# Last node step of each graph layer: its sums read from the staging tile instead of through DRAM

### What does this kernel compute?

```python
def _rgcn_layer(x, edge_index, edge_type, edge_attr, basis, att, root, bias):
    weight = jnp.einsum('rb,bio->rio', att, basis)
    H = jnp.einsum('ni,rio->nro', x, weight)
    # edges, plus one loop edge of the last type for each node
    msg = H[src, et] * ea[:, None]
    summ = jax.ops.segment_sum(msg, dst, num_segments=n)
    cnt = jax.ops.segment_sum(jnp.ones_like(ea), dst, num_segments=n)
    return summ / cnt[:, None] + x @ root + bias

h_out = _rgcn_layer(h, edge_index, edge_type, edge_attr, basis1, att1, root1, bias1)
h = jax.nn.relu(_layer_norm(h + h_out, ln1_g, ln1_b))
h_out = _rgcn_layer(h, edge_index, edge_type, edge_attr, basis2, att2, root2, bias2)
h = jax.nn.relu(_layer_norm(h + h_out, ln2_g, ln2_b))
```

### What does the change do?

For the last node step of each layer (k = 48) ScalarE no longer stores the staging tile to DRAM, SyncE's program no longer waits for that store nor loads the tile back, and TensorE takes the staging tile itself as the stationary operand. TensorE's wait is now for ScalarE's last copy of the layer (`staged` at `NW` = 196). The other 48 steps are as they were.

```diff
@@ products(k), TensorE
-                            e.wait_ge(sums_in[j], 16 * (k // 2 + 1))
+                            if k < NT - 1:
+                                of = sums[j]
+                                e.wait_ge(sums_in[j], 16 * (k // 2 + 1))
+                            else:
+                                of = stage[k % 2][:, :, :, :, :].rearrange("p c b q w -> p c b (q w)")
+                                e.wait_ge(staged, NW)
                             for b in range(BASES):
                                 for c in range(2):
-                                    m = nc.tensor.matmul(psX[:, 0:D], sums[j][:, c, b, :], basis[:, c, b, :], start=False, stop=(b == BASES - 1 and c == 1))
+                                    m = nc.tensor.matmul(psX[:, 0:D], of[:, c, b, :], basis[:, c, b, :], start=False, stop=(b == BASES - 1 and c == 1))
                             m.then_inc(done, 1)
@@ ScalarE
-                            if k == PER - 1:
+                            if k == PER - 1 and n < NT - 1:
                                 e.dma_start(sums_d[n], stage[n % 2][:, :, :, :, :].rearrange("p c b k w -> p (c b k w)")).then_inc(kept[n % 2], 16)
@@ load(k), SyncE
-                            e.wait_ge(kept[j], 16 * (k // 2 + 1))
+                            if k < NT - 1:
+                                e.wait_ge(kept[j], 16 * (k // 2 + 1))
...
-                            e.dma_start(sums[j][:, :, :, :].rearrange("p c b w -> p (c b w)"), sums_d[k]).then_inc(sums_in[j], 16)
+                            if k < NT - 1:
+                                e.dma_start(sums[j][:, :, :, :].rearrange("p c b w -> p (c b w)"), sums_d[k]).then_inc(sums_in[j], 16)
```

### Where does the old version spend its time?

One profiled execution on the slowest core, in us unless ns is written; L12 is line 12 of the kernel. 1 busy time (PEld: TensorE's weight loads), 2 busy tenths in 40 slices (PEclk: granted clock), 3 DMA queues, 4 the chain that ended last, 5 costly groups with the idle time before them and its releaser, 6 DMA issues. The chain is left out here.

```text
span 4430.1 us, 65579 instructions
## 1 busy us (share of the span) xinstructions
PE 3890.8 (88%) x18755; PEld 3213.9 (73%) x18755; DVE 2430.5 (55%) x5810; ACT 773.0 (17%) x1369; POOL 3145.4 (71%) x3148
## 2 busy tenths in 40 slices
PE   3889999999999799999999999938888999999620
PEld 2678888888888678888888888826666788888510
DVE  6854555555455456555665566535653166545358
ACT  0122222111100022222111100002212222222200
POOL 2477777777777477777777777737777777777740
PEclk8999999999999899999999999969999999999855
DMA  6356665555555466666555555451111122212265
GB/s 216 102 188 215 212 203 198 192 188 184 177 167 159 130 204 210 211 212 199 189 189 192 172 181 166 143 123 32 32 32 42 32 61 77 51 42 59 51 236 191
DMA packets 282223, 648.88 MB, mean 146 GB/s; under 512 B 77507, under 2 KB 171492, under 8 KB 256653
## 3 DMA queue, kind: packets, MB, share of 16 engines
q0 software_dynamic: 126928, 270.11, 22.3%
q1 hardware_dynamic: 121761, 231.67, 15.6%
q10 hardware_dynamic: 33196, 142.92, 8.3%
HBM read 466.14 MB, written 186.31 MB: 147 GB/s over the span
## 5 line engine op out<-in xcount | busy, mean ns | idle before, releaser
L926 POOL DMA_INDIRECT e_got<-h_d,src_t x1960 | 1981.6, 1011 | 599.5 <-issue 430.3
L1017 PE MATMUL e_psA<-e_by_node,e_got 128*128 128x256 f32 x7840 | 1771.0, 382 | 62.5 <-SPq L1114 57.2
L1017 PEld LDWEIGHTS e_psA<-e_by_node,e_got 128*128 128x128 f32 x7840 | 1476.8, 191 | 271.2 <-issue 79.5
L1503 POOL DMA_INDIRECT rec<-gat_table,srt x896 | 926.9, 1034 | 305.5 <-issue 272.8
L876 DVE SCALAR_TENSOR_TENSOR e_by_node<-iota_row,rel_t,coef 128x256 f32<-128x256 f32 x1960 | 899.1, 482 | 347.4 <-PE e_psA L1017 333.8
L986 PE MATMUL e_psX<-basis,e_sums 128*128 128x256 f32 x3136 | 698.0, 381 | 16.2 <-DMA e_sums<-sums_d 16.2
L986 PEld LDWEIGHTS e_psX<-basis,e_sums 128*128 128x128 f32 x3136 | 599.2, 191 | 141.3 <-issue 46.1
L1053 ACT ACTIVATE e_stage<-e_psA 128x512 f32<-128x512 f32 x392 | 234.0, 597 | 2239.5 <-PE e_psA L1017 2239.5
L814 DVE TENSOR_TENSOR e_rooted_rows<-e_psX,e_bias 128x256 f32<-128x256 f32 x98 | 41.6, 425 | 800.6 <-PE e_psX L986 800.6
L1582 PE MATMUL f_psU<-f_xT,f_w 128*128 128x256 f32 (+1 forms) x1600 | 390.1, 387 | 28.2 <-ACT f_xT L1650 26.0
L1597 PE MATMUL f_psY<-f_w,f_hid 128*128 128x256 f32 x1568 | 392.4, 393 | 0.0
(11 more groups left out here) (379 smaller groups left out, 2761.6 us busy)
## 6 DMA issues: line engine op xcount, KB each, us to landing
sums_d<-e_stage ACTq DMA_DIRECT2D x98, 1024.0 KB
e_sums<-sums_d SPq DMA_DIRECT2D x98, 1024.0 KB
e_got<-h_d,src_t POOLq DMA_INDIRECT x1960, 2.9
y_d<-f_y ACTq DMA_DIRECT2D x24, 1024.0 KB
o_y<-y_d SPq DMA_DIRECT2D x45, 512.0 KB, 6.5
rec<-gat_table,srt POOLq DMA_INDIRECT x896
e_own<-h_d SPq DMA_DIRECT2D x98, 128.0 KB
run_d<-rec SPq DMA_DIRECT2D x16, 768.0 KB
```

The source lines that it names most:

```text
L926: e.indirect_dma_start(out=got[:, j, :], out_offset=None, in_=h_d[l][:, :], in_offset=bass.IndirectOffsetOnAxis(ap=src_t[:, s:s + 1], axis ...
L1017: m = nc.tensor.matmul(psA[:, bass.ds(places[s % 4] + c * (CELL // 2), CELL // 2)], got[:, j, c * P:(c + 1) * P], by_node[s % MADE][:, :, ...
L1503: e.indirect_dma_start(out=rec[:, n, 0:REC], out_offset=None, in_=gat_table[:, :], in_offset=bass.IndirectOffsetOnAxis(ap=srt[:, n, 0:1], ...
```

### How fast was the old version?

| what | value |
|---|---|
| time, median of 3 runs (lowest to highest) | 4431.38 us (4431.14 to 4434.73) |
| the profiled execution: its time / its span | 4431.77 us / 4430.1 us |
| TensorE matmul busy | 3890.8 us, 88% |
| GpSimd busy | 3145.4 us, 71% |
| VectorE busy | 2430.5 us, 55% |
| mean granted clock of TensorE | 0.949 of full speed |
| products with the bases, L986 | 3136 matmuls, 698.0 us |
| DMA moved | 648.88 MB, of it 98 stores and 98 loads of the sums, 1024 KB each |

### What did the forecast say?

Bound by a chain at each layer's end, where TensorE waits for the last sums to go to DRAM and back, not by an engine. 10.3 + 11.1 = 21.4 us less gives 4410.0 us, range 4403.5 to 4416.5.

### Faster or slower?

Change in run time: -0.46%.

The changed kernel takes 4412.06 us, the median of 5 runs (4407.50 to 4418.08), against 4431.38 us of before, also 5 runs (4430.24 to 4434.73): 19.3 us less by the medians. The ratio, new time over old, is 0.9954, with a 95% interval of 0.9942 to 0.9965, that is between 15.5 and 25.7 us less. The prediction said 4410.0 us.

The account below looks back on a forecast made before the run.

Parts of the forecast that it names:

- TensorE's pause: Ahead of each layer's last products: idle for the sums' DRAM round trip, 7.27 us in layer 1, 8.90 in layer 2, goes.
- the slowness of the products with the basis matrices: Last products of each layer: 10.10 us in layer 1, 9.23 us in layer 2, would take 7.07 us without the pause.
- 10.3 us in layer 1: End of layer 1: gain of 7.27 us idle time plus 3.03 us from faster products.
- 11.1 us in layer 2: End of layer 2: gain from 8.90 us idle time plus products of 9.23 us falling to 7.07 us.
- the rest moves up: Rest of each layer's tail (normalizing, last store, barrier): moves earlier unchanged, with no gain or loss of its own.
- VectorE's wait of 11.64 us in layer 2: End of layer 2, for the `x_new` stores behind SyncE's wait: runs in parallel, adds nothing, doesn't hold back the gain.
- the low clock at the start of layer 2: Start of layer 2, granted clock 0.67: a shorter disturbance ahead may shift that low stretch, give or take some 3 us.
- a low clock that reaches into the next stages: Stages behind the tails: takes back all 21 us and more, about 4434 us; no chance of its own given.

### Why was the prediction right?

The prediction was that the last node step of each layer stands in a chain with nothing beside it, that reading the staging tile takes TensorE's pause and the slowness of the products with the basis matrices behind it out of that chain, that this gives 10.3 us in layer 1 and 11.1 us in layer 2, and that the rest moves up: 4410.0 us, range 4403.5 to 4416.5. Measured were 4412.06 us against 4431.38 us, ratio 0.9954 (0.9942 to 0.9965), and when the same two kernels were run again 4403.86 us against 4432.64 us, ratio 0.9944 (0.9927 to 0.9960). That the first median came within 2.1 us of the forecast is in part luck, as the second, 6.1 us below it, shows; what the ends of the two layers gave is not.

- **The main cause is that TensorE no longer waits for its own sums to go to DRAM and back.** From ScalarE's last copy to VectorE's first use of the last products it took 20.09 us in layer 1 and 21.35 us in layer 2; now 9.63 and 10.13 us, 21.68 us less in these two tails where 21.4 us were forecast. The pauses ahead of the products, 7.27 and 8.90 us, are gone altogether. With the tile read on chip but the store, SyncE's wait and the load kept, the kernel took 4412.89 us against 4431.54 us, ratio 0.9961 (0.9946 to 0.9975), so the 4 MB less of traffic is not the gain.
- **The products behind the pause were slow because TensorE's clock had fallen, as forecast.** They took 10.10 and 9.23 us and take 7.07 us now. With the pause kept but filled with matmuls that nothing reads they took 7.17 and 7.07 us and the kernel 4426.33 us against 4431.54 us: about 5 of the 21.7 us. The granted clock over these products was 0.71 and 0.77, between the levels of 1.2 and 2.4 GHz, against 1.00 in the changed kernel and with the pause filled. The Trainium skill, in "TensorE: Matmul & The Clock Gate", section "HAM oscillation — how this bites in real kernels", describes a wait for a DMA that makes TensorE start its next matmuls at the low clock; here the trace agrees, 10.10 us in place of 7.07 us, at a granted clock of 0.71, behind 7.27 us of idle time.
- **VectorE's wait of 11.64 us in layer 2 for the stores of `x_new`, the new node rows that SyncE's program stores, was rightly left out of the sum, but it is the next in line.** It ran beside TensorE's pause. With the last load issued by ScalarE, so that SyncE's stores wait for nothing, and the round trip through DRAM kept, the wait was gone and the kernel took 4428.17 us against 4431.54 us, ratio 0.9998 (0.9987 to 1.0010). With the tile read on chip and SyncE's wait kept, however, that wait became the end of the chain in layer 2: 13.86 us in place of 10.13 us. The change takes both away, which is why the forecast held; 3.7 us of it hang on the second part.
- **The rest moved up unchanged, as forecast.** From VectorE's sum of layer 2 to the first gather of the third stage it is 39.20 us before and 39.09 us after. The pause between the layers also stays, and the clock at the start of layer 2 with it: 0.65 in the 20 us that answer to the 0.67 of before.
- **What was not seen is a wait of GpSimd in the third stage, ahead of a scatter.** The doubts that the prediction put a size on were the low clock at the start of layer 2, some 3 us, and a low clock that reaches into the next stages and takes back all 21 us. The profiled execution lost 1.97 us between the two tails and 9.24 us in the third stage, where GpSimd waits for positions that VectorE works out from TensorE's products: 14.2 us in that execution, 7.0 us in the one of before, but 5.7 us in a second profile of the same changed kernel. That first execution also had a lower clock in that stage (0.95 against 0.97 over 430 us), the second had not, so it is not a lasting effect of the change. With that wait taken out of both kernels, by putting the scatter 16 gathers later in GpSimd's program, they took 4423.43 and 4400.03 us, a difference of 23.4 us. The missing 2 us of the first comparison and the 7 us too many of the second (28.8 us by the medians) are within what the executions differ by: 21.4 us lies in the intervals of both ratios (15.5 to 25.7 us and 17.7 to 32.4 us). In the second profile of the changed kernel 6.6 us of its difference from before stand in stretches ahead of and between the tails that the change doesn't touch.

How long the way through DRAM was can be read from the rows of before: the store is issued at 1487.28 us, the load at 1491.22 us, and the products start at 1496.59 us, 9.3 us for 1 MB each way. The Trainium skill, in "DMA: Bandwidth & Descriptors", section "Anatomy of one DMA — SWDGE (gpsimd) path", puts the fixed part of a DMA at about 2.0 us, mostly the receipt of the last write, and the rest by bytes. Two of them in series would by that have about 4 us of fixed cost, an estimate; the figure is for DMAs that GpSimd issues, and these are issued by ScalarE and SyncE. The trace shows no stretches without traffic of that size. Its windows from the issue of the store to the first product (last number GB/s):

```profile
1487.28:1487.75 0.47, 0.41 (x1) 0.30 (x2) 0.44 (x3) 0.47 (x1) 0.00 (x0) 1.00 0.00 0
1487.75:1490.75 3.00, 1.58 (x4) 0.38 (x2) 0.26 (x1) 0.12 (x1) 0.00 (x0) 1.00 0.85 350
1490.75:1491.75 1.00, 0.00 (x0) 0.00 (x0) 0.00 (x0) 0.00 (x0) 0.00 (x0) 1.00 0.00 0
1491.75:1496.59 4.84, 0.00 (x0) 0.00 (x0) 0.00 (x0) 0.00 (x0) 0.00 (x0) 0.56 0.85 268
```

About 1.5 of the 9.3 us pass without bytes moving. The last window moves 1.3 MB, more than the load, so part of it is other traffic, and how much of it is a fixed cost stays open.

### What carries over to other kernels?

A round trip through DRAM that double buffering hides in every step but the last is still paid in full in the last, once for each barrier (here 96 steps without idle time ahead of the products and two with 7.27 and 8.90 us): look at the end of a loop for a pause that the middle doesn't have, and price with it the slower clock of the matmuls behind it. Before counting on such a gain, look for what else waits on the same queue, as here the stores behind SyncE's wait, since it will be the next to end last. When a profile gives back part of a gain elsewhere, cut both spans at the same instructions and profile the same kernel once more before explaining it.

### What did the runs show of the hardware?

- Behind a pause of 7.27 us the 32 float32 matmul instructions of a node step took 10.10 us in place of 7.07 us, at a granted clock of 0.71, and behind one of 8.90 us 9.23 us, at 0.77. The length of the pause doesn't tell the cost: in other executions of kernels that keep the pause the same products took 9.97 us behind 6.84 us, 9.10 us behind 7.33 us, 9.80 us behind 7.73 us and 9.17 us behind 8.13 us.
- Matmuls of the identity with itself, issued only to fill the pause, took that cost away: 7.17 and 7.07 us, at a granted clock of 1.00. In layer 2 no idle time was left between them and the products, so part of the last of them may have stood in the way.
- Executions of the kernel before spread over 15 us on one chip (4424.86 to 4439.90, 20 runs), with the granted clock at 0.948 to 0.950 in all: a gain of 20 us is clear of it, one of 3 us, as with the last load issued by ScalarE and nothing else changed, is not.
